# Hybrid layer on eight cores: where the first tiles of each feed-forward and of the segment attention are made, and in which order its projection units run

**Trace summary.** The page is one execution under the profiler, slowest core; times in us unless marked ns, Lnnn a source line. Parts: engine busy times, 40 slices in busy tenths (PEclk is TensorE's granted clock), DMA queues, the critical chain, the costliest instruction groups (busy, mean ns, idle before and its releaser), DMA issues.

```text
span 4443.8 us, 67872 instructions; the slowest of 8 cores (4435.3 to 4443.8 us)
## 1 busy us (share of the span) xinstructions
PE 3822.0 (86%) x23297; PEld 1969.8 (44%) x23297; DVE 2474.5 (56%) x4980; ACT 1737.8 (39%) x2715; POOL 783.9 (18%) x821
## 2 busy tenths in 40 slices
PE   4998988859899898885979989888697998988779
PEld 2444445434444444543444444444344444444434
DVE  4234546875533464785643346478563335648855
ACT  1223535544322353544522244354442224445444
POOL 3400011240330001123033000123204100112310
PEclk9999999969899999996989999999798999999889
DMA  7101030032500003003240100200333010210211
GB/s 153 24 1 20 1 57 1 1 58 76 133 1 12 8 1 57 1 1 57 97 113 1 20 1 9 49 1 11 70 112 77 1 20 1 35 23 1 43 35 57
DMA packets 65596, 160.12 MB, mean 36 GB/s; under 512 B 7280, under 2 KB 7280, under 8 KB 65264
## 3 DMA queue, kind: packets, MB, share of 16 engines
q0 software_dynamic: 45696, 86.00, 12.0%
q1 hardware_dynamic: 19568, 69.77, 4.5%
HBM read 199.79 MB, written 35.65 MB: 53 GB/s over the span
## 4 chain that ended last, share of the span: by engine, by line
PE 72%; DVE 11%; issue 8%; ACT 4%; DMA 2%; POOL 2%; DVEq 0%; SPq 0%; ACTq 0%; POOLq 0%
PE acc L375 27%; PE psA L375 25%; PE psB L375 12%; DVE bst L767 3%; DVE a L1037 3%; PE psA L659 2%; PE psA L576 1%; ACT a L1210 1%; POOL warena L260 1%; PE acc L723 1%; DMA bvb_s<-bvb 1%; DMA x_tm<-x 1%; DVE ptbuf L1126 1%; ACT a L1320 1%; PE psA L661 1%
## 5 line engine op out<-in xcount | busy, mean ns | idle before, releaser
L375 PE MATMUL psA<-a,warena 128*128 128x512 bf16 x3072 | 694.1, 385 | 68.0 <-DVE a L827 62.0
L375 PEld LDWEIGHTS psA<-a,warena 128*128 128x128 bf16 x3072 | 303.1, 99 | 443.5 <-issue 95.1
L375 PE MATMUL acc<-a,xn_fm 128*128 128x512 bf16 x2048 | 452.5, 379 | 2.2 <-ACT xn_fm L1266 2.2
L375 PE MATMUL psB<-xn_fm,warena 128*128 128x512 bf16 x1696 | 403.5, 381 | 12.1 <-ACT xn_fm L1314 5.4
L375 PE MATMUL acc<-warena,a 128*128 128x512 bf16 x1792 | 402.4, 379 | 0.0
L767 DVE BATCH_NORM_STATS2 bst<-x_tm 128x6 f32<-128x512 f32 x512 | 326.6, 680 | 81.9 <-DMA bvb_s<-bvb 38.6
L1320 ACT ACTIVATE a<-psB,smalls_s 128x512 bf16<-128x512 f32 x212 | 145.7, 687 | 473.0 <-PE psB L375 473.0
L1210 ACT ACTIVATE a<-xn_fm,smalls_s 128x512 bf16<-128x512 bf16 x512 | 319.0, 709 | 0.7
L375 PEld LDWEIGHTS acc<-a,xn_fm 128*128 128x128 bf16 x2048 | 197.6, 98 | 229.0 <-issue 2.4
L375 PE MATMUL acc<-warena,ebuf 128*128 128x512 bf16 x1280 | 291.9, 379 | 0.0
L1037 DVE TENSOR_REDUCE a<-psA 128x1 f32<-128x512 f32 (+3 forms) x512 | 215.8, 482 | 112.6 <-PE psA L661 112.6
(11 more groups left out here) (181 smaller groups left out, 6035.0 us busy)
## 6 DMA issues: line engine op xcount, KB each, us to landing
out<-x_tm SPq DMA_DIRECT2D x64, 512.0 KB, 2.6
x_tm<-x SPq DMA_DIRECT2D x48, 512.0 KB, 3.9
warena<-wrT POOLq DMA_DIRECT2D x64, 256.0 KB, 9.7
warena<-wvfT POOLq DMA_DIRECT2D x64, 256.0 KB, 23.0
warena<-wkfT POOLq DMA_DIRECT2D x64, 256.0 KB, 13.7
x_tm<-x SPq DMA_DIRECT2D x4, 2048.0 KB, 26.3
warena<-wkb POOLq DMA_DIRECT2D x32, 256.0 KB, 9.2
warena<-wqb POOLq DMA_DIRECT2D x32, 256.0 KB, 9.0
```

What stands on the lines that cost most here:

```text
L375: last = pe.matmul(out, l, r, start=(k == 0), stop=(k == len(pairs) - 1))
```

**Old kernel.**

| | before |
|---|---|
| median of 3 runs | 4446.39 us |
| the profiled execution: time / span of its slowest core | 4445.29 / 4443.8 us |
| PE (TensorE matmul) busy | 3822.0 us (86%) |
| DVE (VectorE) busy | 2474.5 us (56%) |
| ACT (ScalarE) busy | 1737.8 us (39%) |
| POOL (GpSimd) busy | 783.9 us (18%) |
| mean granted TensorE clock, core 1 | 0.943 |
| chain that ended last, by engine | PE 72%, DVE 11%, issue 8%, ACT 4%, DMA 2%, POOL 2% |

**Task.**

```python
x = x + attn_a(layernorm(x))   # full attention over 2048 tokens, one head of 1024
x = x + ffn(layernorm(x))
x = x + attn_b(layernorm(x))   # 4 segments of 512 tokens, 8 heads of 128, memory M, z
x = x + ffn(layernorm(x))

# ffn: x_prev is x shifted by one token
xr = mu_r * x + (1 - mu_r) * x_prev
xk = mu_k * x + (1 - mu_k) * x_prev
out = sigmoid(xr @ W_r) * (square(relu(xk @ W_k)) @ W_v)

# attn_b, for each segment in turn (sq, sk = elu(q) + 1, elu(k) + 1)
a_mem = (sq @ M) / (sq @ z + eps)
v_delta = v - (sk @ M) / (sk @ z + eps)
M, z = M + sk.T @ v_delta, z + sum(sk)
a_dot = softmax(causal(q @ k.T / sqrt(128))) @ v
a = gate * a_mem + (1 - gate) * a_dot
```

**Patch.** The first 512 tokens of each stage behind another are normalized, transposed and (for the feed-forwards) mixed inside the stage ahead. For feed-forward 0 this lies in tiles 10 to 15 of attention A, for attention B's segment 0 in group 3 of feed-forward 0, and for feed-forward 1 in the last two segments of attention B, as a unit row "T" of a fifth segment. The opening of attention B keeps two k units, two q units and four v units; the others move to later slots, k and q two heads ahead of their use and v four heads ahead. The place of each weight changes with the parity of the batch row, W_v of feed-forward 0 is loaded after its place has held the normalized tiles, and the loads of the last weights of a row are issued in two parts. The number of matmuls is the same. The diff is cut to its core; of ScalarE's part, which follows VectorE's, two places are shown.

```diff
 def weight_order():
     out = []
     for b in range(BL):
-        out += [("wq0", b, 0), ("wk0", b, 2)] if b == 0 else [("A", b, 1)]
-        out += [("wr1", b, 0), ("wv1", b, 2), ("wk1", b, 1), ("wkb", b, 1), ("wqb", b, 0),
-                ("wvb", b, 2), ("wr2", b, 0), ("wk2", b, 1), ("wv2", b, 2)]
+        s1, s2 = (1, 2) if b % 2 == 0 else (2, 1)
+        out += [("wq0", b, 0), ("wk0", b, s2)] if b == 0 else [("A", b, s1)]
+        out += [("wr1", b, 0), ("wv1", b, s2), ("wk1", b, s1), ("wkb", b, s1), ("wqb", b, 0),
+                ("wvb", b, s2), ("wk2", b, s2), ("wr2", b, 0), ("wv2", b, s1)]
     return out
 WEIGHTS = weight_order()
+SLOT = {(name, b): slot for name, b, slot in WEIGHTS}
+SLOT["A", 0] = 1
+
...
 def opening_units():
-    out = [("T", 0, c, 0) for c in range(4)]
-    out += [("k", 0, h, 0) for h in range(H - 1)] + [("q", 0, h, 0) for h in range(H - 1)]
-    out += [("v", 0, j // 2, j % 2) for j in range(8)]
-    out += [("T", 1, c, 0) for c in range(4)]
-    return [u + (3 + i % 5,) for i, u in enumerate(out)]
+    t = [("T", 0, c, 0, 6 + c % 2) for c in range(4)]
+    out = [("k", 0, 0, 0), ("k", 0, 1, 0), ("q", 0, 0, 0), ("q", 0, 1, 0)]
+    out += [("v", 0, t, 0) for t in range(4)]
+    return t + [u + (3 + i % 5,) for i, u in enumerate(out)]
 def slot_units(G, h):
-    t = [("T", G + 2, h - 2, 0, 2)] if G + 2 < NSEGS and 2 <= h <= 5 else []
-    v = [("v", G + 1, h // 2, h % 2, 7)] if G + 1 < NSEGS else []
-    if h == 0:
-        return t, v, [("k", G, H - 1, 0, 7)], [("q", G, H - 1, 0, 7)]
-    if G + 1 < NSEGS:
-        return t, v, [("k", G + 1, h - 1, 0, 7)], [("q", G + 1, h - 1, 0, 7)]
+
+    n = H * G + h
+    t = [("T", G + 1, h, 0, 2)] if h < 4 else []
+    v = [("v", (n + 4) // H, n % 4, (n + 4) % H // 4, 7)] if n + 4 < H * NSEGS else []
+    if n + 2 < H * NSEGS:
+        return t, v, [("k", (n + 2) // H, (n + 2) % H, 0, 7)], [("q", (n + 2) // H, (n + 2) % H, 0, 7)]
     return t, v, [], []
+
+
...
@@ -235,19 +246,22 @@
         if name == "wk1":
             eng.wait_ge(e_qT.sem, e_qT.n(b, NG - 1, NC - 1))
             eng.wait_ge(e_as.sem, 16)
-        elif name in ("wr1", "wv1") and b == 0:
+        elif name == "wv1":
+
+            eng.wait_ge(e_fmT.sem, e_fmT.n(b, 0, 3))
+        elif name == "wr1" and b == 0:
             eng.wait_ge(e_pre.sem, 1)
         elif name == "wr1":
             eng.wait_ge(e_rT.sem, e_rT.n(b - 1, 1, NT - 1, 1))
-        elif name == "wv1":
-            eng.wait_ge(e_fvT.sem, e_fvT.n(b - 1, 1, NT - 1, 1))
         elif name == "wqb":
             eng.wait_ge(e_rT.sem, e_rT.n(b, 0, NT - 1, 1))
         elif name == "wkb":
             eng.wait_ge(e_fkT.sem, e_fkT.n(b, 0, NG - 1, NC - 1))
         elif name == "wvb":
             eng.wait_ge(e_fvT.sem, e_fvT.n(b, 0, NT - 1, 1))
-        elif name in ("wr2", "wk2", "wv2"):
+        elif name == "wk2":
+            eng.wait_ge(e_uT.sem, e_uT.n(b, U_AT[find("v", NSEGS - 1, 3, 1)]))
+        elif name in ("wr2", "wv2"):
             eng.wait_ge(e_uT.sem, e_uT.n(b, NU - 1))
         elif name == "A":
             eng.wait_ge(e_fkT.sem, e_fkT.n(b - 1, 1, NG - 1, NC - 1))
...
+    def ln_tile(b, f, g, t):
+
+        if f == 0 and g == 0:
+            return warena[:, SLOT["wv1", b], t, :]
+        return xn_tm[:, t, :]
+
+    def xk_of(f, g):
+        return xk0 if f == 1 and g == 0 else xrxk[:, 1, :, :]
+
+    def muxk_of(f, g):
+        return relu_b if f == 1 and g == 0 else mux[:, 1, :, :]
+
...
@@ -351,20 +377,33 @@
         for b in range(BL):
             loads(b, ("wq0", "wk0", "A"))
-            ln_rstd(b, 0)
-            loads(b, ("wr1", "wv1"))
+            for g in range(4):
+                ln_rstd(b, 0, g)
+            loads(b, ("wr1",))
             residual(b)
+            ln_rstd(b, 1, 0)
+            ln_rstd(b, 1, 1)
             loads(b, ("wk1",))
-            ln_rstd(b, 1)
-            loads(b, ("wkb", "wqb"))
-            ln_rstd(b, 2)
+            loads(b, ("wv1",))
+            ln_rstd(b, 1, 2)
+            ln_rstd(b, 1, 3)
+            ln_rstd(b, 2, 0)
+            ln_rstd(b, 2, 1)
+            loads(b, ("wkb",))
+            loads(b, ("wqb",))
             loads(b, ("wvb",))
+            ln_rstd(b, 2, 2)
+            ln_rstd(b, 2, 3)
             for G in range(NSEGS):
                 for h in range(H):
                     add_heads(b, G, h)
-                    if G == NSEGS - 1 and h == 1:
-                        loads(b, ("wr2", "wk2", "wv2"))
-            ln_rstd(b, 3)
+                    if G == NSEGS - 1 and h == 3:
+                        loads(b, ("wk2",))
+                    if G == NSEGS - 1 and h == 5:
+                        loads(b, ("wr2", "wv2"))
+                if G > 0:
+                    ln_rstd(b, 3, G - 1)
+            ln_rstd(b, 3, 3)
     POOL_DONE = 9
...
+        def fm_half(b, k, half, bank, src):
+
+            for dci in range(2):
+                dc = 2 * half + dci
+                for t in range(4):
+                    op = pe.transpose(pbb[bank][:, 512 * dci + 128 * t:512 * dci + 128 * t + 128],
+                                      src[t][:, 128 * dc:128 * dc + 128], identb[:])
+            op.then_inc(e_fmT.sem, 1)
...
+        def turn_segment(b, u):
+
+
+            kind, G, j, dh, bank = u
+            L, k = (2, 2 * G + 1) if G < NSEGS else (3, 1)
+            pe.wait_ge(e_apA.sem, e_apA.n(b, L, k))
+            pe.wait_ge(e_apD.sem, e_apD.n(b, L, k))
+            for dci in range(2):
+                for t in range(4):
+                    c = 512 * dci + 128 * t
+                    op = pe.transpose(pbb[bank][:, c:c + 128],
+                                      xn_tm[:, t, 128 * (2 * j + dci):128 * (2 * j + dci) + 128], identb[:])
+            op.then_inc(e_uT.sem, 1)
+
         def ffn(b, f):
-            k0 = 0 if f == 0 else 4
+            k0 = 3 * f
             L = 1 if f == 0 else 3
             def front(g):
+                if g == 1 and f == 0:
+                    pe.wait_ge(e_pvE.sem, e_pvE.n(b, NT - 1, 1))
+                if g == 1 and f == 1:
+                    pe.wait_ge(e_acc.sem, e_acc.n(b, NSEGS - 1, H - 1))
+                    units_evacuated(b, UNITS[-1])
+                    units_evacuated(b, UNITS[-2])
                 pe.wait_ge(e_apA.sem, e_apA.n(b, L, 2 * g + 1))
                 pe.wait_ge(e_apD.sem, e_apD.n(b, L, 2 * g + 1))
-                if g == 0 and f == 0:
-                    pe.wait_ge(e_ex.sem, e_ex.n(b, NT - 1))
-                if g == 0 and f == 1:
-                    units_evacuated(b, UNITS[-1])
-                    units_evacuated(b, UNITS[-2])
-                if g > 0:
+                if g > 1:
                     fm_ready(b, k0 + g - 1)
-                fm_transposes(b, k0 + g, [0, 1, 2, 3])
+                for half in range(4):
+                    if half == 2:
...
-            if f == 0:
-                pe.wait_ge(e_pvE.sem, e_pvE.n(b, NT - 1, 1))
-            else:
-                pe.wait_ge(e_acc.sem, e_acc.n(b, NSEGS - 1, H - 1))
-            front(0)
             for g in range(NG):
                 kmm(g)
                 if g + 1 < NG:
                     front(g + 1)
+                elif f == 0:
+                    fm_ready(b, 3)
+                    for u in OPENING[0:2]:
+                        turn_segment(b, u)
+                    for u in OPENING[2:4]:
+                        units_evacuated(b, U_BEFORE[u])
+                        turn_segment(b, u)
                 rmm(g, 0)
                 rmm(g, 1)
                 vmm(g, 0)
...
@@ -604,6 +664,13 @@
                         pe.wait_ge(e_qE.sem, e_qE.n(b, 0, NC - 1))
                     query(t // 4 + 1, 2 * (t % 4))
                     query(t // 4 + 1, 2 * (t % 4) + 1)
+                if t in (12, 13):
+                    pe.wait_ge(e_ptD.sem, e_ptD.n(b, t - 1))
+                    pe.wait_ge(e_ptA.sem, e_ptA.n(b, t - 1))
+                    pe.wait_ge(e_apA.sem, e_apA.n(b, 1, 1))
+                    pe.wait_ge(e_apD.sem, e_apD.n(b, 1, 1))
+                    for half in (2 * (t - 12), 2 * (t - 12) + 1):
+                        fm_half(b, 0, half, half % 2, [ln_tile(b, 0, 0, i) for i in range(4)])
                 if t == 0:
                     colsums()
                 else:
...
@@ -617,42 +684,33 @@
                 if U_BEFORE[u]:
                     units_evacuated(b, U_BEFORE[u])
                 if kind == "T":
-                    pe.wait_ge(e_apA.sem, e_apA.n(b, 2, 2 * G + 1))
-                    pe.wait_ge(e_apD.sem, e_apD.n(b, 2, 2 * G + 1))
-                    for dci in range(2):
-                        for t in range(4):
-                            c = 512 * dci + 128 * t
-                            op = pe.transpose(pbb[bank][:, c:c + 128],
-                                              xn_tm[:, t, 128 * (2 * j + dci):128 * (2 * j + dci) + 128], identb[:])
-                    op.then_inc(e_uT.sem, 1)
+                    turn_segment(b, u)
                     return
...
```

(158 more changed lines are left out.)

205 lines of the change are left out of this document (98 added, 107 removed).

**Forecast.** TensorE was taken to bound feed-forward groups and attention A, with gain in its idle time between stages. 4 x (40 + 25 - 8) = 228 us gives 4218; keeping 17 makes 4235 us, 8 in 10 between 4175 and 4330.

**Outcome.** Faster: a run takes 0.8% less time than it did.

| | before | after |
|---|---|---|
| median | 4448.7 us | 4413.7 us |
| ratio, with its 95% interval | | 0.992 (0.990 to 0.994) |
| the profiled execution: time / span of its slowest core | 4445.29 / 4443.8 us | 4409.03 / 4407.3 us |
| PE busy | 3822.0 us (86%) | 3786.5 us (86%) |
| DVE busy | 2474.5 us (56%) | 2502.1 us (57%) |

The median of before is that of four executions here, one more than ahead of the prediction. The gain is 35 us; 211 us were forecast.

What follows compares the result with a forecast made beforehand.

Steps and rivals of the forecast that it cites:

- The idle time at the openings of the feed-forwards: TensorE's waits for normalized tiles (84.2 us) and mixing (62.0 us) go: 36 us a row, plus 4 for transposes and evacuations between.
- inside stages in which the releasing engines have room: All three openings, two feed-forwards and attention B, move into stages whose releasing engines have room, removing TensorE's waits there.
- Attention B's opening: Of 55 us, idle time, transposes and 14 of 22 units go; W_v's load holds v units until about 1730: 25 us a row.
- The last segment: Attention B's last segment takes the 14 units and feed-forward 1's normalizing and mixing; 8 us a row given back.
- The other side: VectorE limits attention B's last segment and late W_v loads stall both feed-forwards: some 50 us a row back, 4430 us; within 2% 0.05.

**Why the prediction was wrong.**

The forecast was 4235 us (4175 to 4330). The measured time is 4413.7 us, 179 us more.

**The idle time at the openings of the feed-forwards: right in place, wrong in what it is worth.** The forecast took 146 us of PE's waits off the path and 4 us a row more, 40 us a row. The waits did go: in the second row, 18.0 us ahead of feed-forward 0 and 20.8 us ahead of feed-forward 1. But both feed-forwards then took 16.6 and 16.3 us longer from their first product to their last. The step that failed is that the work of all three openings moves "inside stages in which the releasing engines have room": the forecast put the cost of this inside the feed-forwards and attention A at nothing, and it gave no figure for the room. The low busy shares (DVE 56%, ACT 39%) did not show room where it was needed; what counts is what stands ahead of what on each engine.

**The main cause, shown:** the change made VectorE compute each group's normalization factors, 0.16 us of work, behind the last sum of the group ahead, and ScalarE needs them before it normalizes and then empties the first W_k products. TensorE's wait for that evacuation rose from 6.0 to 83.8 us, and the period from one group to the next from 44.73 to 46.73 us. With the factors alone made earlier the kernel took 4341.7 us, 72 us less, with 18.4 us of that wait left and the period back at 44.73 us. Put into the kernel before by itself, the late place of the factors raised that wait from 6.0 to 34.6 us and the time by 21 us (12 to 32), so it costs time even without the rest of the change. The forecast did not price this line of the diff.

**Two smaller holes in the same stages.** In feed-forward 0's first group ScalarE normalized and mixed for 7.4 us ahead of the first evacuation, while PE began its products at once and then waited 7.16 us (1.17 us before the change): moving the evacuations ahead in the first groups, on top of the early factors, gave 29 us more. In feed-forward 1, four statistics stood ahead of the evacuation of group 1's transposes; PE waited 7.22 us and not 1.34 us; spreading them brought an execution of 4387.7 us, some 25 us less. The idle time ahead of a stage had hidden most of both: as long as PE started late, ScalarE and VectorE had nearly done this work by then. An opening is not only idle time of the engine that waits, it is also the time in which its helpers fill the pipeline.

**Attention B's opening: right.** 25 us a row were forecast, bound by the load of W_v, and 26.5 us came in the second row; PE waits for W_v in it (15.1 us over the rows), and also for W_q (21.2 us).

**The last segment: right that it gives back, too small a size.** 8 us a row were forecast for attention B's last segment; the slots of attention B, one for each segment and head, took 14.3 us more. The forecast took TensorE to be nearly empty in this segment from a stretch in which it was busy 3.89 of 20 us (2060 to 2080 us). That stretch lies behind the segment, whose last product ended at 2055.4 us; it is the idle time ahead of feed-forward 1. In the last 20 us that hold the segment's end (2040 to 2060 us) TensorE was busy 9.64 us. The work itself fits: when VectorE's mixing came one slot later, after ScalarE's half of it, the segment took 60.9 us (59.0 before the change, 71.2 with it) and the kernel 4378.5 us, 35 us less. The excess was VectorE standing 3.49 and 5.42 us for ScalarE inside its slots, each time with PE waiting 6.93 us behind it.

**Attention A.** The forecast put no cost there. In the second row it took 6.5 us more, of which the 32 transposes moved into it are about 3.6 us by their time elsewhere; PE also waits 4.78 us for the evacuation of the last but one tile, which stands behind the mixing on VectorE (1.56 us before). No run took this apart.

**The first row.** It gained 3.6 us where the others gained 9.3 to 13.7 us. At its first transposes PE waited 18.08 us for VectorE, against 2.77 us before: the change issues a load later, so that GpSimd works on the tiles while VectorE normalizes them, and one normalization took 16.12 us, not 0.8 us. The forecast did not look at this. The wait grew by 15.3 us, against 179 us missing in all, and no run took it apart.

**The other side.** The strongest way to no change was said to be VectorE as the limit in the last segment and late loads of W_v for both feed-forwards. The first was half right, in the order of work and not in its amount; the second did not happen, as no wait for that load stands in PE's list. With all four places mended, on another chip, the kernel ran at a ratio of 0.959 (0.939 to 0.979) to the kernel before. In three of its four executions the slowest of cores 0 to 3 took 4246.1 to 4248.0 us, where the slowest of the same four took 4442.3 to 4446.7 us with the kernel before, 196 us less, so most of the 211 us that the forecast counted was there to be had, and the four places account for all but some 15 us. That these are the wait of the first row is not shown.

The Trainium skill, Perfetto Trace Analysis, section Optimization Strategy, says that a kernel whose busiest engine changes over time may gain by interleaving those regimes. The runs agree, and the order of the interleaved work sets how much: interleaved as first written the ratio was 0.992, and 0.959 (0.939 to 0.979) with the four places mended.

**What to carry to other kernels.**

When a stage's start is pulled into the stage ahead, list for every engine what now stands between a full buffer and the instruction that empties it, for the first groups above all; an engine at 40% busy can still be late at every one of them. When the issue of a transfer is moved, look too at what its engine now begins earlier, and beside whose work. Price an operation that two engines need by where it stands, not by its length: move it as early as its inputs allow. Half-products that two engines make for each other should be asked for one step after they are begun, and an opening's idle time should be counted as gain only after the work that it had hidden is laid out again.

**What the runs showed of the hardware.**

Around group 2 of feed-forward 0, with a wait of TensorE of 1.84 us, its granted clock was 1.00; around the start of feed-forward 0, with waits of 4.78 and 7.16 us, it was 0.76. Windows of the changed kernel (us: busy time of PE, PEld, DVE, ACT and POOL, the granted clock, DMA share, GB/s); the last two are the end of attention B and the start of feed-forward 1:

```profile
1500.00:1520.00 20.00, 12.38 (x47) 5.17 (x48) 11.05 (x24) 6.18 (x9) 1.71 (x2) 0.76 0.00 0
...
1560.00:1580.00 20.00, 18.11 (x84) 8.03 (x83) 16.13 (x30) 10.22 (x17) 0.00 (x0) 1.00 0.00 0
...
2040.00:2060.00 20.00, 9.16 (x40) 4.68 (x42) 16.48 (x31) 11.82 (x20) 13.53 (x19) 0.59 1.02 156
2060.00:2080.00 20.00, 12.73 (x65) 5.90 (x65) 9.33 (x18) 4.81 (x8) 0.51 (x2) 0.84 0.30 54
```

1.00 is the 2.4 GHz level throughout; 0.76, 0.59 and 0.84 are means of stretches partly at the 1.2 GHz level. In the kernel before, the end of attention B was at the 1.2 GHz level throughout (0.50):

```profile
2040.00:2060.00 20.00, 9.64 (x76) 7.59 (x73) 13.15 (x33) 4.84 (x11) 7.46 (x7) 0.50 0.81 129
```

The same kernel took about 4446 us on one chip and about 4487 us on another, 0.9% more, which is more than the 0.8% that the change brought. On the second chip the excess lay in cores 4 to 7, at a granted clock of about 0.934; the slowest of cores 0 to 3 took 4442.3 to 4446.7 us, at about 0.945, in eight of nine executions.

A VectorE operation that takes 0.8 us (normalizing a tile of 128x1024) took 16.12 us once in the changed kernel, while GpSimd did 13 operations on tiles of the same size in 15.32 us without a pause.
